# Revised orders of turns on five engines, Lambda by one transpose, and the first chunk's w turned step by step

## The chip, the cores and the metric

The kernel runs on one core of one Trainium2 chip. The metric is the device time of one execution in microseconds (us). The kernel before took 105.9 us, the median of three runs (105.88 to 106.42).

## The reference, cut to what matters

`x` holds 128 sequences of 32 steps with 128 features, and `cond_1024` (here `t`) one row of 128 features per sequence. The block is a conditioned state-space layer and a feed-forward layer:

```python
mod = t @ Wm + bm        # shift_a, scale_a, gate_a, shift_ff, scale_ff, gate_ff
y_mod = _ln(y) * (1 + scale_a) + shift_a
a_y = _s5(y_mod, Lam_re, Lam_im, B_re, B_im, C_re, C_im, D_diag, log_step)
y = y + gate_a * a_y
scale_c, shift_c = split(t @ Wc + bc)
y_norm = _ln(y) * (1 + scale_c) + shift_c
y_mod = y_norm * (1 + scale_ff) + shift_ff
h = gelu(y_mod @ W1 + b1)
return y + gate_ff * (h @ W2 + b2)
```

`_s5` is a linear recurrence over the 32 steps with 32 complex states. Its decay is exp((Lam_re + i Lam_im) exp(log_step)). All data are float32.

## The kernel before, in words

**Tiling.** The 32 steps are cut into `NC` = 8 chunks of `STEPS` = 4 steps. A chunk is a tile of 128 sequences by 512 columns (4 steps of 128 features), and 512 columns of float32 fill one PSUM bank. For each chunk c the work is this:

1. `raw1` and `mean1` on VectorE (DVE) take the statistics of x. `rstd_of(0, c)` on GpSimd (POOL) turns them into a scale and a bias. `norm1(c)` on ScalarE (ACT) writes n1 with them.
2. `turn_n(c)` on TensorE (PE) transposes n1's four steps into the bank `p_t1`. `scale_input(c)` on DVE writes uT from it.
3. `state_inputs`, `state_carried` and `state_outputs` on PE do the recurrence two steps at a time. After each pair `state(c, k)` on DVE reads PSUM and writes the state z, on which the next pair and the outputs wait.
4. `gate_state` and `add_state` on DVE write y1. For chunks 2 to 7 the term D_diag * u comes from POOL, by `shift_x`, `scale_skip` and `add_skip`; for chunks 0 and 1 PE adds it (`early_skip`).
5. `raw2` and `mean2` on DVE and `rstd_of(1, c)` on POOL make the second norm. For chunks 2 to 6, `norm2` (ACT), `scale_w` (DVE) and `shift_w` (POOL) write w. For chunks 0, 1 and 7 DVE writes it alone, by `scale_direct_w` and `shift_direct_w`, one instruction per step.
6. `turn_w(c)` on PE transposes w into the bank `p_t2`. `high_v(c)` on ACT copies it as fp32r into v_hi, and `low_v(c)` on DVE writes the remainder v_lo. For chunk 0 the copy is plain float32 (`v_first`) and there is no remainder.
7. `hidden(f, c)` on PE, for f from 0 to 3, multiplies v by a quarter of W1: for chunks 1 to 7 by three fp32r matmuls, w1_lo with v_hi, w1_hi with v_hi, w1_hi with v_lo; for chunk 0 by one in float32. `gelu(f, c)` on ACT writes h. `feed_forward(f, c)` on PE multiplies it by W2 into the bank `p_y[c % 2]`.
8. `add_ff(c)` on DVE adds y1, and SyncE (SP) stores the result. The last chunk goes in four parts.

**Before the first chunk**, PE multiplies the conditioning by Wm and Wc. DVE computes exp(Lambda * dt) in a long chain of [128, 1] instructions. For it the three rows log_step, Lam_im and Lam_re are loaded into one partition of `lam_rows`, and PE turns each into a column by a matmul with a single 1 (L1037, L1042). `warm` multiplies ones by ones into a free bank.

**What sets the order.** Each engine runs one list, written out by hand and in order, and waits on semaphores. PE's list is at the end of the kernel: the preparation, chunk 0 and 1, then a loop over i from 1 to 6 that takes chunk i's feed-forward together with chunk i + 2's recurrence, and last chunk 7's feed-forward. ACT, DVE and POOL have lists of the same kind with a loop over i. `low_w1` (L570) writes w1_lo = W1 - w1_hi, once, on DVE between `scale_input(3)` and `low_v(1)`; `hidden(0, 1)` waits for it.

**The lists that the change touches**: PE's from L1034, its loop after `hidden(3, i)`; ACT's from L850, with its loop's places of `gelu(1, i)`, `norm2(i + 1)` and `norm1(i + 3)`; DVE's from `state(2, 0)` on; POOL's from `skip_tables()` on. Operations recorded through a helper carry the helper's line: L875 is every transpose, L926, L927 and L911 the recurrence's matmuls, L1026 every `feed_forward` matmul, L286 the power in `rstd_of`, L318 `add_skip`, L354 `shift_w`.

Of the kernel before, what the change touches and what calls it, by code (L numbers as in the profile page):

```python
# [7 lines left out]
ALU = mybir.AluOpType  # L8
# [5 lines left out]
STEPS = 4  # L14
# [19 lines left out]
def conditioned_s5_block(nc, x, cond, Wm, bm, Lam_re, Lam_im, B_re, B_im, C_re, C_im, D_diag,  # L34
# [10 lines left out]
    with ExitStack() as ctx:  # L45
# [55 lines left out]

        lam_rows = sb("lam_rows", [1, 3, 4, P])
        lam = sb("lam", [128, 3])
# [98 lines left out]
        gated_ready, y1_ready = sem("gated_ready"), sem("y1_ready")  # L202
        w_part_ready, w_ready, w_in_psum = sem("w_part_ready"), sem("w_ready"), sem("w_in_psum")
        v_hi_ready, v_lo_ready = sem("v_hi_ready"), sem("v_lo_ready")
        w1_done, h_ready, w2_done = sem("w1_done"), sem("h_ready"), sem("w2_done")
# [17 lines left out]
        def _(sp):  # L223
# [3 lines left out]

            def load_lam(source, k, landed):
                sp.dma_start(lam_rows[:, k, :, :], source.rearrange("(o g p) -> o g p", o=1, g=1)
                             .broadcast_to([1, 4, P])).then_inc(landed, 16)  # L230

            load_lam(log_step, 2, log_step_landed)
            load_lam(Lam_im, 1, lam_landed)
            load_lam(Lam_re, 0, lam_landed)
            load_x(0)
# [26 lines left out]
        def _(pool):  # L262
# [87 lines left out]
            def shift_w(c):  # L350
                if c >= RING:
# [43 lines left out]
            skip_tables()  # L395
            shift_x(2)
            rstd_of(0, 3)
            scale_skip(2)
            rstd_of(1, 1)
            pool.wait_ge(w_ready, 2)  # L400
            add_skip(2)
            shift_x(3)
            scale_skip(3)
            add_skip(3)
            rstd_of(1, 2)
            rstd_of(0, 4)
            for i in range(1, NC):
# [5 lines left out]
                if i + 3 < NC:  # L413
                    shift_x(i + 3)
                if i + 4 < NC:
                    rstd_of(0, i + 4)
                if i + 2 < NC:
                    rstd_of(1, i + 2)

        @block.vector  # L420
        def _(dve):
# [147 lines left out]

            def low_w1():  # L570
                dve.wait_ge(w1_hi_ready, 1)
                dve.tensor_tensor(w1_lo[:, :], w1_sb[:, :], w1_hi[:, :].bitcast(F32), ALU.subtract) \
                   .then_inc(w1_split, 1)

            def split_b2():
# [60 lines left out]
            def shift_direct_w(c):  # L636
# [5 lines left out]
                for j in range(STEPS):  # L642
                    at = slice(j * D, (j + 1) * D)
                    ins = dve.scalar_tensor_tensor(w[:, s, at], w_part[:, s, at], rstd[1][:, c, j:j + 1],  # L644
                                                   shift2[:, :], ALU.mult, ALU.add)
                ins.then_inc(w_ready, 1)

# [68 lines left out]
            state(2, 0)  # L716
            scale_direct_w(1)
            shift_direct_w(1)
            state(2, 1)
            scale_input(3)  # L720
            low_w1()
            low_v(1)
# [3 lines left out]
            mean2(2)  # L726
            raw1(4)
            mean1(4)
            state(3, 0)
            for i in range(1, NC):  # L730
# [8 lines left out]
                if i >= 2 and i + 2 < NC:  # L739
                    state(i + 2, 0)  # L740
                if i + 1 < NC - 1 and i not in (2, 3):
                    scale_w(i + 1)
                if i >= 2 and i + 2 < NC:
                    state(i + 2, 1)
                if i in (2, 3):
                    scale_w(i + 1)
# [14 lines left out]
        def _(act):  # L761
# [16 lines left out]
            def norm2(c):  # L778
# [7 lines left out]
                ins.then_inc(n2_ready, 1)  # L786

            def high_v(c):
                act.wait_ge(w_in_psum, c + 1)
                if c >= RING:  # L790
                    act.wait_ge(w1_done, NF * (c - RING + 1))
                into = v_first[:, :] if c == 0 else v_hi[:, c % RING, :]
                nc.scalar.copy(into, p_t2[:, :]).then_inc(v_hi_ready, 1)  # L793

# [54 lines left out]
            nc.scalar.copy(b2_hi[32:33, :], b2_rows[32:33, :]).then_inc(b2_hi_ready, 1)  # L849
            high_v(0)  # L850
            gelu(0, 0)
# [3 lines left out]
            gelu(3, 0)  # L855
            high_v(1)
            for i in range(1, NC):
                gelu(0, i)
                if i <= 3:
                    gelu(1, i)  # L860
                if i + 1 < NC - 1:
                    norm2(i + 1)
                if i >= 4:
                    gelu(1, i)
                if i + 3 < NC:
                    norm1(i + 3)
# [6 lines left out]
        def _(pe):  # L873
# [17 lines left out]
            def turn_n(c):  # L891
                if c >= 1:
                    pe.wait_ge(uT_ready, c)
                for j in range(STEPS):
                    pe.wait_ge(n1_ready, STEPS * c + j + 1)
                    last = turn(p_t1[:, j * D:(j + 1) * D], n1[:, c % 4, j * D:(j + 1) * D], NB)
                last.then_inc(n_in_psum, 1)

            def turn_w(c):
# [119 lines left out]
            def feed_forward(f, c, js=range(STEPS)):  # L1019
# [3 lines left out]
                for j in js:  # L1023
# [4 lines left out]
                    if ends:  # L1028
# [7 lines left out]
            pe.wait_ge(log_step_landed, 16)  # L1036
            pe.matmul(p_t1[:, 2:3], lam_rows[:, 2, :, :].rearrange("o g p -> o (g p)"), ones[0:1, 0:1],  # L1037
                      start=True, stop=True).then_inc(lam_in_psum, 1)
            warm(p_c, 3)
            pe.wait_ge(lam_landed, 32)  # L1040
            for k in range(2):
                last = pe.matmul(p_t2[:, k:k + 1], lam_rows[:, k, :, :].rearrange("o g p -> o (g p)"),  # L1042
                                 ones[0:1, 0:1], start=True, stop=True)
            last.then_inc(lam_in_psum, 1)
            pe.wait_ge(condT_ready, 1)
            pe.wait_ge(wmod_a_landed, 16)
            modulation_by_feature(p_y[0][:, 0:NB], 0)
            modulation_by_feature(p_y[0][:, NB:2 * NB], D).then_inc(modT_in_psum, 1)
            pe.wait_ge(wmod_landed, 16)
            modulation(p_h[0][:, 0:3 * D], 2 * D, 3 * D, bm_landed).then_inc(mod_b_in_psum, 1)  # L1050
# [19 lines left out]
            state_inputs(0)  # L1070
            state_carried(0)
            pe.wait_ge(cT_plain_ready, 1)
            pe.wait_ge(q_table_ready, 1)
            pe.matmul(p_y[0][:, 2 * D:3 * D], q_table[:, :, :].rearrange("k g p -> k (g p)"), cT[:, :],
                      start=True, stop=True).then_inc(cT_in_psum, 1)
            early_skip(0, [1, 2, 3])
            state_outputs(0)
# [11 lines left out]
            early_skip(1, range(STEPS))  # L1089
            turn_w(0)  # L1090
            state_carried(1)
# [17 lines left out]
            for i in range(1, NC - 1):  # L1109
# [12 lines left out]
                hidden(3, i)  # L1122
                if i == 2:
                    feed_forward(2, i)
                    turn_w(i + 1)
                else:
                    turn_w(i + 1)
                    feed_forward(2, i)
                if i + 3 < NC:
                    turn_n(i + 3)  # L1130
# [38 lines left out]
```

## Time and profile before

| what | value |
|---|---|
| median of 3 runs | 105.9 us (105.88 to 106.42) |
| the profiled execution, own time | 104.86 us |
| its span | 103.1 us, 2061 instructions |
| PE busy | 97.5 us (95%), 667 matmuls |
| PEld (weight loads beside PE) | 84.1 us (82%) |
| DVE busy | 77.2 us (75%) |
| POOL busy | 65.0 us (63%) |
| ACT busy | 54.4 us (53%) |
| granted TensorE clock | 1.00 in every stretch |

A float32 matmul is recorded as two matmuls, a transpose and an fp32r matmul as one. A matmul's recorded length holds its pipeline, so that successive ones overlap; what one costs PE is the distance from its start to the next one's start. A DVE, ACT or POOL instruction's cost is its length or that distance. `[0.76 <-POOL w L354]` behind a row says how long the engine sat idle before it and what ended that.

### The profile page before, as it was taken

Reading aid. Unit: us, or ns where it says so; the run is one execution under the profiler, and the core shown is the slowest. Engines: PE = TensorE matmul, PEld = TensorE weight load, DVE = VectorE, ACT = ScalarE, POOL = GpSimd, SP = SyncE. Lnnn points to the kernel's source line nnn. Section 1 sums busy time; section 2 is a strip of 40 time slices with the busy share of each in tenths; the row PEclk is TensorE's granted clock in tenths of the full one; section 3 lists DMA queues with packets and bytes.
Section 4 is the critical chain, followed back from the end, with each engine's and each line's share of the span. In section 5 each row is a group of like instructions: output and inputs, shape, how many; then the busy total and the mean of one; then the engine's idle time right before and its main releaser. Section 6 shows DMA issues by size and latency. Waiting matters only on the chain.

```text
span 103.1 us, 2061 instructions
## 1 busy us (share of the span) xinstructions
PE 97.5 (95%) x667; PEld 84.1 (82%) x667; DVE 77.2 (75%) x301; ACT 54.4 (53%) x121; POOL 65.0 (63%) x118
## 2 busy tenths in 40 slices
PE   5999899999999999979999999998999999999990
PEld 5887488986777989678978897987898989888880
DVE  5299987998997999999495968957695489807072
ACT  0604927992565252873955495459537352373600
POOL 2975497648594998799979887896959604000000
PEclk9999999999999999999999999999999999999999
DMA  1678980000000000200200020011001100020202
GB/s 31 142 230 244 283 327 20 6 3 3 0 0 0 0 6 3 102 0 0 102 0 6 0 102 0 0 42 66 0 0 56 45 0 0 10 102 0 102 25 76
DMA packets 4537, 5.51 MB, mean 53 GB/s; under 512 B 872, under 2 KB 2350, under 8 KB 4527
## 3 DMA queue, kind: packets, MB, share of 16 engines
q1 hardware_dynamic: 4108, 5.18, 15.3%
q10 hardware_dynamic: 290, 0.20, 0.7%
q8 instruction: 5, 0.08, 0.3%
q14 instruction: 6, 0.04, 0.1%
q0 software_dynamic: 128, 0.00, 0.1%
HBM read 3.29 MB, written 2.10 MB: 52 GB/s over the span
## 4 chain that ended last, share of the span: by engine, by line
PE 53%; POOL 20%; DVE 11%; ACT 6%; DMA 3%; issue 3%; SPq 2%; POOLq 0%; DVEq 0%; ACTq 0%
PE p_y L1026 17%; POOL rstd L286 6%; PE p_t L875 5%; PE p_h L991 5%; PE p_h L995 4%; PE p_h L992 4%; DMA x_sb<-in_x_dram 3%; ACT n L784 3%; POOL x_shifted L301 3%; POOL w L354 2%; POOL skip L318 2%; POOL skip_part L309 2%; PE p_bc L926 2%; PE p_bc L911 2%; DVE raw_stats L446 2%
## 5 line engine op out<-in xcount | busy, mean ns | idle before, releaser
L799 ACT ACTIVATE h<-p_h,b_col 128x512 f32<-128x512 f32 x32 | 21.6, 686 | 26.7 <-PE p_h L995 23.5
L1026 PE MATMUL p_y<-w_sb,h 128*128 128x128 f32 x232 | 30.8, 277 | 0.4 <-ACT h L799 0.3
L1026 PEld LDWEIGHTS p_y<-w_sb,h 128*128 128x128 f32 x232 | 28.2, 192 | 1.6 <-ACT h L799 1.3
L286 POOL TENSOR_TENSOR rstd<-var_eps,minus_half 128x4 f32<-128x4 f32 x16 | 16.7, 1045 | 0.2
L774 ACT ACTIVATE n<-x_sb,norm_bias,rstd 128x128 f32<-128x128 f32 x32 | 13.2, 488 | 1.6 <-POOL norm_bias L291 1.6
L991 PE MATMUL p_h<-v_hi,w_lo 128*128 128x512 f32 x28 | 12.3, 440 | 0.0
L992 PE MATMUL p_h<-v_hi,w_hi 128*128 128x512 f32 x28 | 11.0, 394 | 0.0
L995 PE MATMUL p_h<-v_lo,w_hi 128*128 128x512 f32 x28 | 11.0, 394 | 0.0
L784 ACT ACTIVATE n<-y,norm_bias,rstd 128x128 f32<-128x128 f32 x20 | 8.2, 483 | 2.3 <-POOL norm_bias L291 2.3
L280 POOL TENSOR_SCALAR var_eps<-mean_var 128x4 f32<-128x4 f32 x16 | 3.7, 232 | 8.5 <-DVE mean_var L453 7.8
L318 POOL TENSOR_TENSOR skip<-skip_part,x_shifted 128x512 f32<-128x512 f32 x6 | 7.6, 1271 | 2.1 <-DVE w L644 1.3
L354 POOL TENSOR_TENSOR w<-w_part,shift 128x512 f32<-128x512 f32 x5 | 6.4, 1279 | 3.4 <-DVE w_part L620 3.4
L594 DVE TENSOR_TENSOR z<-p_bc,shift_state 128x128 f32<-128x128 f32 x15 | 4.3, 285 | 5.4 <-PE p_bc L927 3.2
L301 POOL TENSOR_TENSOR x_shifted<-x_sb,skip_shift 128x512 f32<-128x512 f32 x6 | 8.1, 1357 | 0.1
L653 DVE TENSOR_TENSOR v_lo<-p_t,v_hi 128x512 fp32r<-128x512 f32 x7 | 4.8, 685 | 4.0 <-ACT v_hi L793 4.0
L602 DVE TENSOR_TENSOR p_bc<-p_bc,gate_a 128x512 f32<-128x512 f32 x8 | 5.5, 692 | 3.0 <-PE p_bc L954 2.4
L309 POOL TENSOR_TENSOR skip_part<-n,skip_scale 128x512 f32<-128x512 f32 x6 | 7.6, 1274 | 0.0
L446 DVE BATCH_NORM_STATS2 raw_stats<-x_sb 128x6 f32<-128x128 f32 x32 | 7.3, 278 | 0.1
L446 DVE BATCH_NORM_STATS2 raw_stats<-y 128x6 f32<-128x128 f32 x32 | 7.0, 281 | 0.3
L995 PEld LDWEIGHTS p_h<-v_lo,w_hi 128*128 128x128 f32 x28 | 5.3, 188 | 1.3
L453 DVE BATCH_NORM_AGGREGATE mean_var<-raw_stats 128x2 f32<-128x6 f32 x64 | 6.0, 155 | 0.4
L991 PEld LDWEIGHTS p_h<-v_hi,w_lo 128*128 128x128 f32 x28 | 5.3, 189 | 1.2
(223 smaller groups left out, 201.2 us busy)
## 6 DMA issues: line engine op xcount, KB each, us to landing
x_sb<-in_x_dram SPq DMA_DIRECT2D x8, 256.0 KB, 5.4
out_dram<-y SPq DMA_DIRECT2D x7, 256.0 KB, 2.0
w_sb<-in_L_cond_W_dram SPq DMA_DIRECT2D x2, 256.0 KB, 4.9
wmod<-in_L_cond_Wm_dram SPq DMA_DIRECT2D x1, 256.0 KB, 3.6
out_dram<-y SPq DMA_DIRECT2D x4, 64.0 KB, 1.6
wmod<-in_L_cond_Wm_dram ACTq DMA_DIRECT2D x1, 128.0 KB, 2.3
wmod<-in_L_cond_Wc_dram SPq DMA_DIRECT2D x1, 128.0 KB, 3.9
cond_sb<-in_cond_dram ACTq DMA_DIRECT2D x1, 64.0 KB, 1.9
```

What stands on the lines that cost most here:

```text
L286: pool.tensor_tensor(rstd[k][:, c, :], var_eps[k][:, c, :], minus_half[:, :], ALU.pow) \
L301: pool.tensor_tensor(steps(x_shifted[:, s, :]), steps(x_sb[:, c, :]), over_steps(skip_shift), ALU.add) \
L309: pool.tensor_tensor(steps(skip_part[:, s, :]), steps(n1[:, c % 4, :]), over_steps(skip_scale), ALU.mult) \
L318: pool.tensor_tensor(skip[:, s, :], skip_part[:, s, :], x_shifted[:, s, :], ALU.add) \
L446: ins = dve.bn_stats(raw_stats[k][:, c, j, :], src[:, c, j * D:(j + 1) * D])
L774: nc.scalar.activation(n1[:, c % 4, at], x_sb[:, c, at], ACT.Identity, bias=norm_bias[0][:, c, j:j + 1], scale=rstd[0][:, c, j:j + 1]) \
L784: ins = nc.scalar.activation(n2[:, c % RING, at], y1[:, c, at], ACT.Identity, bias=norm_bias[1][:, c, j:j + 1], scale=rstd[1][:, c, j:j + 1])
L799: nc.scalar.activation(h[:, c % 2, f, :], p_h[f % 2][:, :], ACT.Gelu_apprx_tanh, bias=b1_col[:, f:f + 1]).then_inc(h_ready, 1)
L991: pe.matmul(p_h[f % 2][:, :], w1_lo[:, tile], hi, start=True, stop=False)
L992: pe.matmul(p_h[f % 2][:, :], w1_hi[:, tile], hi, start=False, stop=False)
L995: pe.matmul(p_h[f % 2][:, :], w1_hi[:, tile], lo, start=False, stop=True).then_inc(w1_done, 1)
L1026: ins = pe.matmul(ff_bank[:, j * D:(j + 1) * D], h[:, c % 2, f, j * NB:(j + 1) * NB], w2_sb[:, f, :], start=False, stop=ends)
```

## The change

Six things change.

1. Lam_re and Lam_im are loaded into two partitions of `lam_rows`, and one transpose of two rows takes the place of the two matmuls. It stands between the two `modulation_by_feature` calls. Of the `warm` calls beside it three times become one and one. log_step has a row of its own.
2. `state_carried(0)` comes behind the matmul that makes cT from `q_table`, instead of ahead of it.
3. `turn_first_w` takes the place of `turn_w(0)`: it waits for each step of w(0) by itself, and puts steps 0 and 1 into `p_t2` and steps 2 and 3 into `p_y[1]`. `first_v` takes the place of `high_v(0)`: it copies the first half as soon as two steps are turned, and the second half behind it.
4. `low_w1` goes from DVE to POOL, behind `shift_x(2)`.
5. The statistics, norm and transposes of chunk 4 come earlier: `raw_stats_of(0, 4)` and `mean1(4)` on DVE around `shift_direct_w(1)`, `rstd_of(0, 4)` on POOL right behind `add_skip(2)`, `norm1(4)` on ACT ahead of the loop, `turn_n(4)` on PE at i = 1 ahead of `feed_forward(2, 1)` and `turn_w(2)`. `state(2, 1)` goes ahead of `shift_direct_w(1)`. On POOL `rstd_of(1, 2)` goes ahead of `add_skip(3)`.
6. In the loops: `rstd_of(1, i + 2)` ahead of `rstd_of(0, i + 4)` on POOL; `scale_w(i + 1)` behind `state(i + 2, 1)` on DVE for every i; `gelu(1, i)` ahead of `norm2(i + 1)` on ACT for every i; on PE `turn_w(i + 1)` ahead of `feed_forward(2, i)` for every i but 1, where it stands behind it.

```diff
+            load_row(log_step_row[:, :, :], log_step, log_step_landed)
+            load_row(lam_rows[1:2, :, :], Lam_im, lam_landed)
+            load_row(lam_rows[0:1, :, :], Lam_re, lam_landed)
...
         @block.gpsimd
...
+            def low_w1():
+                pool.wait_ge(w1_hi_ready, 1)
+                pool.tensor_tensor(w1_lo[:, :], w1_sb[:, :], w1_hi[:, :].bitcast(F32), ALU.subtract) \
+                    .then_inc(w1_split, 1)
...
             shift_x(2)
+            low_w1()
             rstd_of(0, 3)
             scale_skip(2)
             rstd_of(1, 1)
             pool.wait_ge(w_ready, 2)
             add_skip(2)
+            rstd_of(0, 4)
             shift_x(3)
             scale_skip(3)
+            rstd_of(1, 2)
             add_skip(3)
-            rstd_of(1, 2)
-            rstd_of(0, 4)
             for i in range(1, NC):
...
+                if i + 2 < NC:
+                    rstd_of(1, i + 2)
                 if i + 4 < NC:
                     rstd_of(0, i + 4)
-                if i + 2 < NC:
-                    rstd_of(1, i + 2)
...
         @block.vector
...
+                    if c == 0 and j < STEPS - 1:
+                        ins.then_inc(w_first_ready, 1)
                 ins.then_inc(w_ready, 1)
...
             state(2, 0)
             scale_direct_w(1)
+            state(2, 1)
+            raw_stats_of(0, 4, [0, 1])
             shift_direct_w(1)
-            state(2, 1)
             scale_input(3)
-            low_w1()
+            raw_stats_of(0, 4, [2, 3])
+            mean1(4)
             low_v(1)
             gate_state(2)
             add_state(2)
             raw2(2)
             mean2(2)
-            raw1(4)
-            mean1(4)
             state(3, 0)
...
                     state(i + 2, 0)
-                if i + 1 < NC - 1 and i not in (2, 3):
-                    scale_w(i + 1)
                 if i >= 2 and i + 2 < NC:
                     state(i + 2, 1)
-                if i in (2, 3):
+                if i + 1 < NC - 1:
                     scale_w(i + 1)
...
         @block.scalar
...
+            def first_v():
+                half = 2 * NB
+                act.wait_ge(w_half_in_psum, 1)
+                nc.scalar.copy(v_first[:, 0:half], p_t2[:, 0:half])
+                act.wait_ge(w_in_psum, 1)
+                nc.scalar.copy(v_first[:, half:2 * half], p_y[1][:, 0:half]).then_inc(v_hi_ready, 1)
...
             high_v(1)
+            norm1(4)
             for i in range(1, NC):
                 gelu(0, i)
-                if i <= 3:
-                    gelu(1, i)
+                gelu(1, i)
                 if i + 1 < NC - 1:
                     norm2(i + 1)
-                if i >= 4:
-                    gelu(1, i)
-                if i + 3 < NC:
+                if i >= 2 and i + 3 < NC:
                     norm1(i + 3)
...
         @block.tensor
...
+            def turn_first_w():
+                pe.wait_ge(skip_parts_ready, 1)
+                for j in range(STEPS):
+                    if j < STEPS - 1:
+                        pe.wait_ge(w_first_ready, j + 1)
+                    else:
+                        pe.wait_ge(w_ready, 1)
+                    half_bank = p_t2 if j < 2 else p_y[1]
+                    last = turn(half_bank[:, j % 2 * D:(j % 2 + 1) * D], w[:, 0, j * D:(j + 1) * D], NB)
+                    if j % 2 == 1:
+                        last.then_inc(w_half_in_psum if j == 1 else w_in_psum, 1)
...
-            warm(p_c, 3)
-            pe.wait_ge(lam_landed, 32)
-            for k in range(2):
-                last = pe.matmul(p_t2[:, k:k + 1], lam_rows[:, k, :, :].rearrange("o g p -> o (g p)"),
-                                 ones[0:1, 0:1], start=True, stop=True)
-            last.then_inc(lam_in_psum, 1)
+            warm(p_c, 1)
             pe.wait_ge(condT_ready, 1)
             pe.wait_ge(wmod_a_landed, 16)
             modulation_by_feature(p_y[0][:, 0:NB], 0)
+            pe.wait_ge(lam_landed, 32)
+            turn(p_t2[:, 0:2], lam_rows[:, :, :].rearrange("k g p -> k (g p)"), 2).then_inc(lam_in_psum, 1)
             modulation_by_feature(p_y[0][:, NB:2 * NB], D).then_inc(modT_in_psum, 1)
+            warm(p_c, 1)
...
             state_inputs(0)
-            state_carried(0)
             pe.wait_ge(cT_plain_ready, 1)
             pe.wait_ge(q_table_ready, 1)
             pe.matmul(p_y[0][:, 2 * D:3 * D], q_table[:, :, :].rearrange("k g p -> k (g p)"), cT[:, :],
                       start=True, stop=True).then_inc(cT_in_psum, 1)
+            state_carried(0)
             early_skip(0, [1, 2, 3])
...
-            turn_w(0)
+            turn_first_w()
             state_carried(1)
             turn_n(2)
...
                 hidden(2, i)
                 hidden(3, i)
-                if i == 2:
+                if i == 1:
+                    turn_n(i + 3)
                     feed_forward(2, i)
                     turn_w(i + 1)
                 else:
                     turn_w(i + 1)
                     feed_forward(2, i)
-                if i + 3 < NC:
+                if i >= 2 and i + 3 < NC:
                     turn_n(i + 3)
                 feed_forward(3, i)
```

## Rows read from the trace of the kernel before

**Rows 1.** The page: busy time by engine, and the chain's shares.

```profile
PE 97.5 (95%) x667; PEld 84.1 (82%) x667; DVE 77.2 (75%) x301; ACT 54.4 (53%) x121; POOL 65.0 (63%) x118
...
PE 53%; POOL 20%; DVE 11%; ACT 6%; DMA 3%; issue 3%; SPq 2%; POOLq 0%; DVEq 0%; ACTq 0%
```

**Rows 2.** Chain of waits, one piece: start us, us, what.

```profile
50.11 0.89 PE p_y L1026 x8
```

**Rows 3.** Timeline of PE, 11 to 25 us: start us, us, engine, line, operands, count.

```profile
11.05 1.49 PE L875 MATMUL p_t<-ident,n 128*128 128x128 f32 x4
...
15.51 0.48 PE L1074 MATMUL p_y<-cT,q_table 64*128 64x128 f32 x2
15.93 0.94 PE L971 MATMUL p_bc<-d_diag,uT 128*128 128x128 f32 x6
...
21.28 0.49 PE L926 MATMUL p_bc<-uT,bT 128*128 128x128 f32 x2 [0.20 <-DVE uT L586]
...
23.50 0.66 PE L875 MATMUL p_t<-ident,w 128*128 128x128 f32 x4
...
24.83 1.12 PE L988 MATMUL p_h<-v_first,w_sb 128*128 128x512 f32 x2
```

**Rows 4.** Timeline of PE, 33 to 72 us.

```profile
33.40 0.60 PE L875 MATMUL p_t<-ident,w 128*128 128x128 f32 x4
...
43.28 0.40 PE L995 MATMUL p_h<-v_lo,w_hi 128*128 128x512 f32 x1
44.43 0.65 PE L875 MATMUL p_t<-ident,w 128*128 128x128 f32 x4 [0.76 <-POOL w L354]
...
47.67 0.40 PE L995 MATMUL p_h<-v_lo,w_hi 128*128 128x512 f32 x1
...
53.96 0.40 PE L995 MATMUL p_h<-v_lo,w_hi 128*128 128x512 f32 x1
...
57.12 0.47 PE L991 MATMUL p_h<-v_hi,w_lo 128*128 128x512 f32 x1
...
70.47 0.39 PE L911 MATMUL p_bc<-z,carry 128*128 128x128 f32 x2
71.15 1.16 PE L1026 MATMUL p_y<-w_sb,h 128*128 128x128 f32 x8 [0.29 <-ACT h L799]
```

**Rows 5.** Timeline of POOL, 27 to 53 us.

```profile
27.24 0.23 POOL L280 TENSOR_SCALAR var_eps<-mean_var 128x4 f32<-128x4 f32 x1 [0.97 <-DVE mean_var L453]
...
33.17 1.27 POOL L318 TENSOR_TENSOR skip<-skip_part,x_shifted 128x512 f32<-128x512 f32 x1 [1.32 <-DVE w L644]
34.40 1.72 POOL L301 TENSOR_TENSOR x_shifted<-x_sb,skip_shift 128x512 f32<-128x512 f32 x1
...
38.76 0.23 POOL L280 TENSOR_SCALAR var_eps<-mean_var 128x4 f32<-128x4 f32 x1
...
40.66 0.23 POOL L280 TENSOR_SCALAR var_eps<-mean_var 128x4 f32<-128x4 f32 x1
...
43.10 1.28 POOL L354 TENSOR_TENSOR w<-w_part,shift 128x512 f32<-128x512 f32 x1 [0.62 <-DVE w_part L620]
45.72 0.23 POOL L280 TENSOR_SCALAR var_eps<-mean_var 128x4 f32<-128x4 f32 x1
...
52.77 1.30 POOL L354 TENSOR_TENSOR w<-w_part,shift 128x512 f32<-128x512 f32 x1 [0.69 <-DVE w_part L620]
```

**Rows 6.** Timeline of DVE, 17 to 47 us.

```profile
17.90 0.70 DVE L602 TENSOR_TENSOR p_bc<-p_bc,gate_a 128x512 f32<-128x512 f32 x1 [0.54 <-PE p_bc L948]
...
31.95 1.14 DVE L644 SCALAR_TENSOR_TENSOR w<-w_part,rstd,shift 128x128 f32<-128x128 f32 x4 [0.74 <-POOL rstd L286]
...
33.80 1.19 DVE L572 TENSOR_TENSOR w_lo<-w_sb,w_hi 128x512 fp32r<-128x512 f32 x1
...
45.93 0.66 DVE L653 TENSOR_TENSOR v_lo<-p_t,v_hi 128x512 fp32r<-128x512 f32 x1
```

**Rows 7.** Timeline of ACT, the copy of chunk 0's v.

```profile
24.19 0.58 ACT L793 COPY v_first<-p_t 128x512 f32<-128x512 f32 x1 [1.03 <-PE p_t L875]
```

More of the change, by code:

```diff
@@ L99, in conditioned_s5_block @@
         gate_ff = sb("gate_ff", [NB, D])
-        lam_rows = sb("lam_rows", [1, 3, 4, P])
+        log_step_row = sb("log_step_row", [1, 4, P])
+        lam_rows = sb("lam_rows", [2, 4, P])
         lam = sb("lam", [128, 3])
@@ L203, in conditioned_s5_block @@
         w_part_ready, w_ready, w_in_psum = sem("w_part_ready"), sem("w_ready"), sem("w_in_psum")
+        w_first_ready, w_half_in_psum = sem("w_first_ready"), sem("w_half_in_psum")
         v_hi_ready, v_lo_ready = sem("v_hi_ready"), sem("v_lo_ready")
@@ L226, in load_x, with load_row @@
                   .then_inc(x_landed[c], 16)
[L228 to L234, printed above, removed]
+            def load_row(row, source, landed):
+                sp.dma_start(row, source.rearrange("(o g p) -> o g p", o=1, g=1).broadcast_to([1, 4, P])) \
+                  .then_inc(landed, 16)
+            load_row(log_step_row[:, :, :], log_step, log_step_landed)
+            load_row(lam_rows[1:2, :, :], Lam_im, lam_landed)
+            load_row(lam_rows[0:1, :, :], Lam_re, lam_landed)
             load_x(0)
@@ L568, in multiply_by_q @@
                                          c_q[0:R, 0:1], other_q[:, :, :], ALU.mult, ALU.add).then_inc(q_table_ready, 1)
[L570 to L573, printed above, removed]
             def split_b2():
@@ L791, in high_v @@
                     act.wait_ge(w1_done, NF * (c - RING + 1))
-                into = v_first[:, :] if c == 0 else v_hi[:, c % RING, :]
-                nc.scalar.copy(into, p_t2[:, :]).then_inc(v_hi_ready, 1)
+                nc.scalar.copy(v_hi[:, c % RING, :], p_t2[:, :]).then_inc(v_hi_ready, 1)
             def gelu(f, c):
@@ L849, in _ @@
             nc.scalar.copy(b2_hi[32:33, :], b2_rows[32:33, :]).then_inc(b2_hi_ready, 1)
-            high_v(0)
+            first_v()
             gelu(0, 0)
@@ L1036, in _ @@
             pe.wait_ge(log_step_landed, 16)
-            pe.matmul(p_t1[:, 2:3], lam_rows[:, 2, :, :].rearrange("o g p -> o (g p)"), ones[0:1, 0:1],
+            pe.matmul(p_t1[:, 2:3], log_step_row[:, :, :].rearrange("o g p -> o (g p)"), ones[0:1, 0:1],
                       start=True, stop=True).then_inc(lam_in_psum, 1)
-            warm(p_c, 3)
-            pe.wait_ge(lam_landed, 32)
-            for k in range(2):
-                last = pe.matmul(p_t2[:, k:k + 1], lam_rows[:, k, :, :].rearrange("o g p -> o (g p)"),
-                                 ones[0:1, 0:1], start=True, stop=True)
-            last.then_inc(lam_in_psum, 1)
+            warm(p_c, 1)
             pe.wait_ge(condT_ready, 1)
```

## The prediction

> **What bounds the kernel now.** I read the page's busy times and its chain first. PE is busy 95% of the span, but the chain that ended last is only 53% PE; 20% of it is POOL, an engine that is busy 63% of the time [rows 1]. So two limits alternate, and I had to find where PE really stops. For that I took the timeline of PE and compared starts. A stretch without waits gives the prices: eight records of `feed_forward` take 0.89 us [rows 2], so a float32 matmul of 128 columns (two records) costs 0.22 and the four transposes of a turn (four records) 0.44; an fp32r matmul of 512 columns costs 0.23 (its neighbours in `hidden` start that far apart). Every distance above these is a hole.
>
> The larger holes are these. At 11.05 the four transposes of n1(0) take 1.49 instead of 0.44, since each waits for ACT; the matmul with `q_table` occupies 15.51 to 15.93, 0.42 instead of 0.22; at 21.28 PE waits for uT(1); from the start of `turn_w(0)` at 23.50 to `hidden(0, 0)` at 24.83 there are 1.33 us with 1.10 of work (two turns and one carried matmul) [rows 3]. At i = 1 the last matmul of `hidden(3, 1)` starts at 43.28 and should end at 43.51, and w(2) lets PE go on at 44.43: a hole of 0.92, the largest behind the start. At i = 2, `hidden(3, 2)` leaves PE free at 53.96 + 0.23 = 54.19. At i = 4, 70.47 to 71.15 is 0.68 for 0.22, a hole of 0.46 that ACT's gelu ended [rows 4].
>
> The hole at 43.51 has its cause in POOL's list, not in PE's. POOL idles for 0.97 ahead of 27.24 and 1.32 ahead of 33.17, and between these and 43.10 it works nearly without a pause until it writes w(2) [rows 5]. So from 27 to 54 us POOL sets the pace, and behind that PE does.
>
> **The change part by part.** The sum is made against the profiled execution, 104.86 us of its own with a span of 103.1. The median of the runs is 105.9, 1.04 more; I carry the difference in us over to it.
>
> *Lambda, warm.* Four short records of PE go, one transpose comes, and one warm matmul of three goes. I cost this at nothing: PE waits for n1(0) at 11.05 with about 1 us of cover (1.49 against 0.44 [rows 3]), and the loads keep their order on SP. If the transpose came late, DVE's Lambda chain would be late by as much. Bounds: 0.1 gained, 0.4 lost (a transpose group's price, should the load be waited for).
>
> *cT ahead of the carry.* The 0.42 us for `q_table` now stand where PE waits for z(0, 0), so `early_skip` starts up to 0.3 us earlier, and DVE, which idled 0.54 at 17.90 for the outputs of chunk 0 [rows 6], starts as much earlier. Against that z(0, 1) comes 0.1 to 0.3 later, and with it mean1(1), n1(1) and turn_n(1), which PE and uT(1) also need. Between a gain of 0.3 and none I take 0.1 at w(0).
>
> *First w in halves.* PE gets nothing from single steps: when it comes to the turn at 23.50, DVE has had w ready for a moment, because `early_skip(1)` stands in front. What is gained is ACT's copy: 0.58 for 512 columns [rows 7] becomes two, of which the first runs beside the second pair of transposes. With half of 0.58 plus a fixed part, 0.35 to 0.4 each, v is there about 0.15 earlier, and the PE hole of 0.23 mostly goes. ACT has nothing else queued then. Bounds: 0.23 gained, 0.1 lost (two fixed parts).
>
> Both gains (0.25 at `hidden(0, 0)`) end soon: the next thing PE needs, w(1), hangs on POOL.
>
> *low_w1 on POOL.* DVE loses 1.19 us [rows 6]. On POOL the nearest row is the add of two 128x512 SBUF tiles, 1.27 at 33.17 [rows 5]. POOL is free at 27.24 - 0.97 = 26.27, about 0.1 earlier now; with 1.27 and a gap it ends at 27.45, so `rstd_of(0, 3)` starts 0.2 later than before. Queued behind it are `scale_skip(2)` and `rstd_of(1, 1)`, and for the latter DVE waits at 31.95 (0.74, ended by POOL's rstd [rows 6]). w(1) thus comes 0.2 later, at 33.29 instead of 33.09. PE turned it at 33.40 [rows 4] and arrives some 0.1 earlier: PE goes on 0.05 earlier than before. `state(2, 1)` and half of chunk 4's statistics fill DVE's 0.74 and cost nothing there. Bounds for `low_w1`: 1.19 and 1.72, the slowest POOL instruction of this size [rows 5].
>
> *Chunk 4 early.* `rstd_of` costs POOL 1.90 (38.76 to 40.66). From 33.17 to 38.76 POOL did `add_skip(2)`, `shift_x(3)`, `scale_skip(3)`, `add_skip(3)`: 5.59 us. Now `rstd_of(0, 4)` comes in (+1.90), `add_skip(3)` goes behind (-1.27), and `shift_x(3)` no longer runs beside DVE's `low_w1`, so 1.30, as the add of the same form at 52.77, instead of 1.72 (-0.42) [rows 5]: 5.80. `rstd_of(1, 2)` starts at 33.37 + 5.80 = 39.17, 0.41 later than before, and w(2) is written at 43.10 + 1.28 + 0.41 = 44.79. But PE has `turn_n(4)` and `feed_forward(2, 1)` to do first: 43.51 - 0.05 + 0.44 + 0.89 = 44.79. The hole of 0.92 is gone, though w(2) is later. ACT has n1(4) done by 38.1 (POOL's rstd by 36.5, four steps on ACT), and h(2, 1) no longer waits behind `norm1(4)`.
>
> Next late is v_lo(2): on DVE it stands behind chunk 3's second statistics, which follow w_part(2), so it starts 0.41 later than 45.93, at 46.34, and ends at 47.0 [rows 6]. PE needs it for the third matmul of `hidden(0, 2)`, before at 47.67 [rows 4], now possible at 46.7, so at 47.05. **PE stands 0.62 ahead.**
>
> *rstd(1) ahead of rstd(0).* At i = 1 POOL now waits for mean2(3) (46.34) where before it did `rstd_of(0, 5)` first, from 45.72. Before, POOL was free for w(3) at 52.77 - 0.69 = 52.08, 6.36 after 45.72 [rows 5]; now at 46.4 + 6.36 = 52.76, and w(3) is there at 54.06, as before. PE arrives at 54.19 - 0.62 = 53.57 and waits 0.5. Then turn_w 0.44, feed_forward 0.89, turn_n 0.44, feed_forward 0.89: `hidden(0, 3)` at 56.77, against 57.12 [rows 4]. **0.35 ahead.** From here POOL catches up: its work for one i is 52.77 - 43.10 - 0.69 = 8.98, while PE took 10.0 with its waits from 47.67 to the same matmul of i = 3 (57.12 + 0.55).
>
> *gelu(1, i) ahead of norm2.* The 0.46 at 70.47 goes [rows 4]; norm2(5) starts about as before, since its rstd comes earlier. `scale_w` behind the second `state` costs nothing: POOL idles 0.69 there (at 52.77 [rows 5]).
>
> Sum: -0.35 - 0.46 = **-0.81**. The profiled execution would take 104.05 with a span of 102.3, and the median 105.1.
>
> One rule weighs on the POOL part. The row shows DVE's subtraction of two SBUF tiles taking 1.19 while POOL's x_shifted beside it took 1.72, against 1.30 for the add of the same form at 52.77 [rows 5, 6]. The Trainium skill, "SBUF — State Buffer", section "Who interferes with whom", says that a DVE instruction with two SBUF inputs contends with a GpSimd instruction that reads SBUF. The trace agrees (1.72 against 1.30). By that rule the 0.42 comes back only if no such DVE instruction stands beside the new places; without it the sum would be -0.39.
>
> **The rivals.** *A, PE alone bounds.* If POOL comes out ahead (w(3) and v_lo(2) in time), the holes of 0.92 and 0.46 go, and the 0.25 won at the start stays: 1.4 to 1.6, so 104.3 to 104.5. For it: PE's 95%. Against it: POOL's list between 27 and 54 us has grown by `low_w1`, and its 0.97 of idle time doesn't hold that.
>
> *B, POOL gives it all back.* DVE work on POOL slows both: `low_w1` takes 1.72 (+0.45) and `shift_x(3)` stays at 1.72 (+0.42), all on the chain to w(3): -0.81 + 0.87 = +0.06, 105.96. For it: the row at 34.40. Against it: beside the new places DVE reads PSUM or has one input. The Trainium skill, "Perfetto Trace Analysis", section "Optimizing Scalar/DVE Operations", says that moving work between DVE and GpSimd might not help since they share a read port. The trace bears it out for one pair of instructions.
>
> *C, slower.* No POOL row writes fp32r. If POOL's subtraction to fp32r runs as several passes, `low_w1` holds up `rstd_of(0, 3)`, `rstd_of(1, 1)`, w(1), and everything to w(3) by the full excess. It decides from 1.27 + 0.81 = 2.1 us on; two passes (2.54) give 106.4, three (3.81) 107.6. Against it: POOL's 512-column rows lie within 1.27 and 1.72 whatever they compute.
>
> *D, it does not do what it says:* the first w's halves and cT's place gain nothing. The sum has nothing of them behind w(1), so it stays.
>
> **How the numbers follow.** The forecast, with D in it, has 0.50, from -0.4 to -1.15 (POOL's terms 0.3 either way); A 0.17; B 0.20; C 0.13. A measurement tells 0.5%, 0.53 us, from no change. Faster by more: 0.41 of the forecast and A, 0.58. Within: 0.09 of the forecast and 0.19 of B, 0.28. Slower: C and the rest of B, 0.14. The range 104.1 to 106.0 leaves out C, the end of B and A's far end.
>
> **What would show it.** Right: no hole ahead of the turn of w(2), one of about 0.5 ahead of w(3)'s, one of 0.3 at the third matmul of `hidden(0, 2)`, none at i = 4; `low_w1` on POOL near 1.27; `hidden(0, 0)` some 0.25 earlier. Wrong: `low_w1` over 2 us (C), x_shifted at 1.7 again (B), w(3) without a wait (A), or matmuls that cost PE more than the prices above, which no term holds.

## The result, and the profile after

The kernel after takes 104.68 us (median; 104.49 to 104.98), the kernel before beside it 106.12 (105.88 to 106.42): ratio 0.987 [0.983, 0.991]. In twelve more runs (e2 below) it is 104.83, against 106.07 for 35 runs of the kernel before beside them, ratio 0.994 [0.990, 0.998]; twelve further runs of the kernel before (e1) have a median of 105.62. So the gain is 1.44, 1.24 or 0.79 us by medians, and about 0.6 by the last ratio. The ratios leave out runs more than 1.5% above the fastest of their kernel, the medians keep them; this decides here, since the kernel before spreads from 104.73 to 107.17 and the kernel after from 104.49 to 105.33. The forecast was 105.1.

The two profiled executions tell another story: 104.86 us before and 104.98 after, spans 103.1 and 103.2. The page after, against [rows 1]:

```profile
PE 98.0 (95%) x662; PEld 84.3 (82%) x662; DVE 77.2 (75%) x300; ACT 54.4 (53%) x122; POOL 66.1 (64%) x119
...
PE 56%; POOL 23%; DVE 11%; issue 4%; ACT 3%; POOLq 0%; DVEq 0%
```

POOL's share of the chain went up, not down. PE at the start, after; first what stands ahead of the stretch of [rows 3]:

```profile
5.85 0.26 PE L882 MATMUL p_t<-ident,lam_rows 2*128 2x2 f32 x1
...
7.48 1.49 PE L889 MATMUL p_h<-wmod,condT 128*128 128x384 f32 x2
8.76 1.46 PE L891 MATMUL p_h<-rows,ones 128*128 128x384 f32 x2
10.15 0.27 PE L882 MATMUL p_y<-ident,b_parts 64*128 64x64 f32 x1
...
12.33 0.60 PE L882 MATMUL p_t<-ident,n 128*128 128x128 f32 x4
12.86 0.43 PE L1078 MATMUL p_y<-other_turned,b_parts 64*128 64x64 f32 x2
...
15.66 0.49 PE L930 MATMUL p_bc<-z,carry 128*128 128x128 f32 x2
...
23.86 0.38 PE L882 MATMUL p_y<-ident,w 128*128 128x128 f32 x2
...
24.76 1.13 PE L1007 MATMUL p_h<-v_first,w_sb 128*128 128x512 f32 x2
```

The two records at 7.48 take 1.28 us to the next row, 0.64 each. In the profile of before the same two stand like this:

```profile
6.38 0.49 PE L887 MATMUL p_y<-condT,wmod 128*128 128x128 f32 x2
...
7.38 0.81 PE L882 MATMUL p_h<-wmod,condT 128*128 128x384 f32 x2
8.02 0.81 PE L884 MATMUL p_h<-rows,ones 128*128 128x384 f32 x2
...
12.64 0.40 PE L1061 MATMUL p_y<-other_turned,b_parts 64*128 64x64 f32 x2
```

There they stand 0.64 apart, 0.32 each. In every profile of this case PE starts at half pace and doubles it at some moment, by 6.4 us in the one of before and at about 10.1 in the one of after; the ratio is that of the clock's two levels, 1.2 and 2.4 GHz, though the granted clock reads 1.00 in both stretches. In this profile of after, PE no longer waits for n1(0): from its four transposes to the next row it is 0.53 (12.33 to 12.86), where it was 1.59 (11.05 [rows 3] to 12.64). So I count from the first matmul behind n1(0), `other_turned` (12.64 before, 12.86 after), wherever I compare the lists.

PE at the holes, after, against [rows 4]:

```profile
43.56 0.40 PE L1014 MATMUL p_h<-v_lo,w_hi 128*128 128x512 f32 x1
43.79 0.60 PE L882 MATMUL p_t<-ident,n 128*128 128x128 f32 x4
...
45.14 0.66 PE L882 MATMUL p_t<-ident,w 128*128 128x128 f32 x4
...
47.35 0.50 PE L1014 MATMUL p_h<-v_lo,w_hi 128*128 128x512 f32 x1 [0.15 <-DVE v_lo L658]
...
54.76 0.66 PE L882 MATMUL p_t<-ident,w 128*128 128x128 f32 x4 [0.61 <-POOL w L356]
...
57.39 0.48 PE L1010 MATMUL p_h<-v_hi,w_lo 128*128 128x512 f32 x1
...
70.81 0.39 PE L930 MATMUL p_bc<-z,carry 128*128 128x128 f32 x2
71.04 1.06 PE L1045 MATMUL p_y<-w_sb,h 128*128 128x128 f32 x8
...
73.94 0.40 PE L1014 MATMUL p_h<-v_lo,w_hi 128*128 128x512 f32 x1
74.48 0.66 PE L882 MATMUL p_t<-ident,w 128*128 128x128 f32 x4
```

The holes ahead of w(2) and at 70.5 are gone, as forecast. The one ahead of w(3) has grown to 0.78 (53.75 + 0.23 to 54.76), and there is a new one of 0.31 ahead of w(5) (73.94 + 0.23 to 74.48). POOL after, against [rows 5]:

```profile
26.48 1.32 POOL L361 TENSOR_TENSOR w_lo<-w_sb,w_hi 128x512 fp32r<-128x512 f32 x1
...
36.88 1.30 POOL L303 TENSOR_TENSOR x_shifted<-x_sb,skip_shift 128x512 f32<-128x512 f32 x1
...
46.81 0.23 POOL L282 TENSOR_SCALAR var_eps<-mean_var 128x4 f32<-128x4 f32 x1 [0.49 <-DVE mean_var L461]
...
51.91 1.55 POOL L320 TENSOR_TENSOR skip<-skip_part,x_shifted 128x512 f32<-128x512 f32 x1
53.42 1.28 POOL L356 TENSOR_TENSOR w<-w_part,shift 128x512 f32<-128x512 f32 x1
```

### The profile page after: what moved, and what is told of

Its sections match the earlier page's. It is cut to its first block, busy times and chain, and to the rows that moved or that the text cites. A ratio compares the mean times of both kernels' runs of the same rounds, so it can differ in the third digit from the quotient of the medians.

```text
span 103.2 us, 2053 instructions
## 1 busy us (share of the span) xinstructions
PE 98.0 (95%) x662; PEld 84.3 (82%) x662; DVE 77.2 (75%) x300; ACT 54.4 (53%) x122; POOL 66.1 (64%) x119
## 4 chain that ended last, share of the span: by engine, by line
PE 56%; POOL 23%; DVE 11%; issue 4%; ACT 3%; POOLq 0%; DVEq 0%
PE p_y L1045 16%; POOL rstd L288 7%; PE p_t L882 5%; PE p_h L1010 5%; PE p_h L1011 4%; PE p_h L1014 4%; POOL skip_part L311 4%; PE p_bc L886 4%; POOL w L356 3%; POOL x_shifted L303 2%; DVE w_part L623 2%; DVE w L647 2%; PE p_bc L1045 2%; PE p_bc L930 2%; PE p_h L889 2%
## 5 line engine op out<-in xcount | busy, mean ns | idle before, releaser
L930 PE MATMUL p_bc<-z,carry 128*128 128x128 f32 x30 | 6.0, 282 | 0.4 <-DVE z L597 0.4
```

## The experiments

Each kernel was run twelve times. "Doubles" is when PE's pace doubles in the one profiled execution of each, read from the distances of its records; then starts in us.

| kernel | median (range) | ratio to before | profile: own time | doubles | `other_turned` | `hidden(0, 3)` | `hidden(0, 5)` |
|---|---|---|---|---|---|---|---|
| e1 before | 105.62 (104.73 to 107.05) | 0.998 [0.993, 1.004] | 106.45 | 11.4 | 14.11 | 58.68 | 78.53 |
| e2 after | 104.83 (104.51 to 105.33) | 0.994 [0.990, 0.998] | 104.94 | 10.1 | 12.82 | 57.38 | 77.07 |
| e3 front only | 104.88 (104.74 to 105.35) | 0.994 [0.990, 0.998] | 104.92 | 8.2 | 12.66 | 57.17 | 77.02 |
| e4 lists only | 104.76 (104.50 to 106.89) | 0.995 [0.990, 1.000] | 106.77 | 12.6 | 14.63 | 59.17 | 78.89 |
| e5 more warm | 104.71 (104.55 to 105.76) | 0.994 [0.989, 0.998] | 104.58 | 5.4 | 12.47 | 56.98 | 76.72 |
| e6 no warm | 104.90 (104.60 to 105.39) | 0.997 [0.992, 1.001] | 104.94 | 10.5 | 12.78 | 57.36 | 77.08 |
| e7 rstd(0) first | 104.40 (104.27 to 105.09) | 0.990 [0.986, 0.994] | 104.81 | 10.2 | 12.89 | 57.50 | 76.91 |
| e8 low_w1 later | 105.48 (105.21 to 105.98) | 1.001 [0.996, 1.005] | 105.43 | 9.7 | 12.62 | 57.84 | 77.57 |
| e9 turn only | 104.97 (104.74 to 105.71) | 0.998 [0.993, 1.002] | 104.74 | 7.7 | 12.47 | 56.99 | 76.81 |
| e10 warm cut | 105.44 (104.91 to 106.25) | 0.998 [0.993, 1.002] | 105.15 | 9.8 | 12.80 | 57.36 | 77.22 |
| e11 front, gelu | 104.88 (104.72 to 105.34) | 0.995 [0.991, 0.999] | 104.92 | 9.7 | 12.62 | 57.17 | 77.04 |
| e12 low_w1 on DVE | 104.54 (104.30 to 105.12) | 0.992 [0.987, 0.996] | 104.87 | 10.2 | 12.89 | 57.59 | 77.00 |

**e1 and e2: the two kernels once more, for their spread and a second profile.**

> The kernel before, unchanged, profiled once more. The two profiles at hand have the same span (103.1 before, 103.2 after) although the timed runs differ by 1.4 us, and in the one of before PE's records come at full pace from 6.4 us on, in the one of after only from 10.4. Theory 'pace': the profile of before is an execution with an early rise of PE's pace, its timed runs have the late one. Then this profile, if its own time is near 106, shows PE's records at the slow distance (about 0.21 per 128-column record) until after 10 us and w(1) and w(2) 0.5 us or more later than in the first profile. Rival 'place': the late pace belongs to the change's new front, and before has the early one in every execution; then this profile repeats the first one (full pace from 6.4) also at 106.

> The changed kernel, unchanged, profiled once more: 104.5 to 105.0. Theory 'pace': if its profile has the early rise, its span is 102.3 or less (the forecast's -0.8 against before's first profile); with the late rise 102.7 to 103.2 again. Rival 'place': the late rise again, always.

The kernel before falls into groups: of its 47 runs on the chip of e1 to e4 16 took 104.73 to 104.93, the others 105.59 to 107.13. The profiled execution that the prediction used, 104.86, belonged to the first group. That of e1 shows the other:

```profile
5.85 1.01 PE L1042 MATMUL p_t<-ones,lam_rows 1*128 1x1 f32 x4
6.79 0.80 PE L887 MATMUL p_y<-condT,wmod 128*128 128x128 f32 x2
...
8.66 1.49 PE L882 MATMUL p_h<-wmod,condT 128*128 128x384 f32 x2
9.94 1.49 PE L884 MATMUL p_h<-rows,ones 128*128 128x384 f32 x2
11.36 0.32 PE L875 MATMUL p_y<-ident,b_parts 64*128 64x64 f32 x1
...
13.58 0.60 PE L875 MATMUL p_t<-ident,n 128*128 128x128 f32 x4
14.11 0.43 PE L1061 MATMUL p_y<-other_turned,b_parts 64*128 64x64 f32 x2
```

PE is at half pace until 11.4 and reaches n1(0) at 13.58 instead of 11.05 [rows 3]. The cover of about 1 us is used up, and everything behind is 1.5 to 1.6 later (`hidden(0, 3)` 58.68 against 57.12 [rows 4], own time 106.45 against 104.86). That is theory 'pace'. e2 rises as late as the first profile of after (10.1) and ends like it; e3, with the same front, rises at 8.2.

**e3 and e4: the front of PE's list alone (Lambda, warm), and all the rest alone.** e3 is the kernel before with the hunks of the change's first point, e4 the kernel after with the old front.

> The kernel before with the change's first part alone (Lambda by one transpose, its place, the warm matmuls three to one and one). Theory 'orders' (as predicted: the front is worth nothing, the lists behind it carry the gain): 0.0 against before, within 0.3 us. Theory 'front': the front carries half of the gain or more: 0.7 us or more faster than before.

> The changed kernel with the front of before (two matmuls for Lambda ahead of the modulation, three warm matmuls). Theory 'orders': 1.1 to 1.6 us faster than before, as the whole change. Theory 'front': at most 0.7 us faster than before.

The front alone brings the median from 106.07 to 104.88 and takes away every run above 105.35. The rest alone has a median as low, 104.76, where theory 'orders' had it. But seven of its twelve runs fall into the early group (104.50 to 104.83) and decide that median; the other five took 105.43 to 106.89, and the profiled one, 106.77, has the late start (`other_turned` at 14.63). Of the 117 runs of the kernel before that stand beside e1 to e12, 36 were early (up to 105.09); by that share seven or more of twelve come up in about 4% of cases. So I take the median of e4 for luck, which isn't shown. What sets the front apart is that the late runs are gone. What the rest does is seen among the early runs, whose fastest go from 104.73 and 104.74 (e1, e3) to 104.51 and 104.50 (e2, e4): about 0.25. From `other_turned` to the start of PE's last row it is 87.00 us in the profile of before, 87.11 in e1, 87.03 in e3, and with the lists 86.90 in that of after and in e2, 86.92 in e4 (that row starts at 99.64 in the profile of before, 99.69 in e3, 99.76 in the one of after). By traces the lists are worth 0.1 to 0.2.

**e5 and e6: the last warm taken four times, and both left out.**

```diff
-            warm(p_c, 1)
+            warm(p_c, 4)
```

> The changed kernel with three more warm matmuls behind the second modulation_by_feature, which gives its preparation on PE the time that before's had at the slow pace (3 x 0.43 us). Theory 'PE time' (the front gains because PE reaches turn_n(0) in time even where its pace doubles only after 10 us): the gain is lost in most executions, median 105.3 to 106.3, spread over 1 us again, and in a profile with a late rise turn_n(0) starts at 13 or later, not at 12.3. Rival 'Lambda' (the single transpose, or its place, is what gains): median 104.8, as the changed kernel.

> The changed kernel without the two warm matmuls around the modulation. Theory 'PE time': PE gets 0.4 to 0.9 us more of cover; the same median or up to 0.3 us less (104.5 to 104.8), and in a profile with a late rise turn_n(0) starts at about 11.5 and n1(0) at 10.5 instead of 10.8. Rival 'activity' (the warm matmuls bring the rise): PE's pace doubles later than 10.4 us, median 105.2 or more.

Theory 'PE time' failed: the median is 104.71, 0.6 under its range, where rival 'Lambda' put it; seven of the twelve runs took 104.55 to 104.72, five 105.34 to 105.76. By an estimate from rows, three calls of 0.42 each at half pace (7.06 to 7.48 in the profile of after) bring the first 384-column matmul of a late execution to 8.75, no earlier than in e1 (8.66), and still the median keeps its gain. So PE time at half pace isn't the whole of it. Without warm nothing moves that these runs can tell. What decides when the pace doubles is not settled by them.

**e9 and e10: the two halves of the front, each on the kernel before.** e9 has Lambda's transpose at the old place with warm still three times; e10 is:

```diff
-            warm(p_c, 3)
+            warm(p_c, 1)
```

> The kernel before with Lambda's two rows in two partitions and one transpose at the old place in PE's list; warm stays three times and nothing else moves. Theory PE time (the front costs PE some 0.8 us less at the slow pace, 4 records of 1.01 against 0.19, and that is all): gains about half of what the whole front does, median 105.3 to 105.5, the spread a little smaller. Rival, the two matmuls with a single 1 are what matters (they cost most of the front's PE time or delay the rise): median 104.95 or less, spread under 0.7, the pace doubled before 11 us in the profile. Rival, place or warm matters: 105.9 or more.

> The kernel before with warm once in place of three times; Lambda's two matmuls stay. Theory PE time: 4 records of about 0.5 us less at the slow pace, so gains like the transpose alone or more: median 105.0 to 105.4. Rival, the two matmuls with a single 1: no gain, median 105.8 to 106.2 and the spread as wide as before (104.8 to 107.1).

At half pace Lambda's four records cost 0.94 (5.85 to 6.79 in e1), the transpose 0.19 (5.85 to 6.04, after); two warms less save 0.85, since Lambda's records begin at 5.00 in e10 instead of 5.85:

```profile
5.00 1.01 PE L1042 MATMUL p_t<-ones,lam_rows 1*128 1x1 f32 x4
```

Both halves took away the latest runs: of 35 runs of the kernel before beside them 25 took more than 105.71, the slowest of e9, and 13 more than 106.25, the slowest of e10. The median of e9 fell below the range of 'PE time' (104.97 against 105.3 to 105.5), that of e10 lies at the edge of its range (105.44 against 105.4). That hints that the matmuls with a single 1 cost more than their PE time, by a later rise of the pace perhaps (7.7 against 9.8 in one profile each). It isn't shown: two sets of runs of the unchanged kernel differ by 0.45 in their medians (105.62 and 106.07), and the ratios of e9 and e10 to before both include 1.

**e7: on POOL rstd(0, i + 4) ahead of rstd(1, i + 2) again.**

```diff
-                if i + 2 < NC:
-                    rstd_of(1, i + 2)
                 if i + 4 < NC:
                     rstd_of(0, i + 4)
+                if i + 2 < NC:
+                    rstd_of(1, i + 2)
```

> The changed kernel with one step of the lists undone: in POOL's loop rstd_of(0, i + 4) is ahead of rstd_of(1, i + 2) again. Theory 'POOL idles' (with rstd(1) first POOL waits 0.5 us for mean2 at i = 1 and 0.4 at i = 3, and w(3) and w(5) are late by that): w(3) written 0.4 to 0.5 us earlier, hidden(0, 3) 0.4 earlier, the end 0.3 to 0.5 earlier: 104.3 to 104.5. Rival 'norm2 late' (the order is needed, since norm2(i + 2) waits for rstd(1) at the end): w(5) no earlier, the end as in the changed kernel or later, 104.8 or more.

This is the fastest kernel, 0.43 under the kernel after by medians and 0.24 by the fastest runs (104.27, 104.51), with its slowest run at 105.09. From `other_turned` to PE's last row it is 86.67, 0.23 less than in the kernel after. The number is that of 'POOL idles', the way there isn't: w(3) isn't earlier, but w(5) is. PE of e7 at i = 4, then its POOL at i = 2 and i = 4:

```profile
74.04 0.40 PE L1014 MATMUL p_h<-v_lo,w_hi 128*128 128x512 f32 x1
74.28 0.66 PE L882 MATMUL p_t<-ident,w 128*128 128x128 f32 x4
```

```profile
51.57 1.27 POOL L320 TENSOR_TENSOR skip<-skip_part,x_shifted 128x512 f32<-128x512 f32 x1
53.53 1.28 POOL L356 TENSOR_TENSOR w<-w_part,shift 128x512 f32<-128x512 f32 x1 [0.69 <-DVE w_part L623]
...
70.95 1.27 POOL L320 TENSOR_TENSOR skip<-skip_part,x_shifted 128x512 f32<-128x512 f32 x1 [0.17 <-POOL skip_part L311]
72.91 1.31 POOL L356 TENSOR_TENSOR w<-w_part,shift 128x512 f32<-128x512 f32 x1 [0.69 <-DVE w_part L623]
```

The turn of w(5) follows the matmul ahead of it without a hole. From `hidden(0, 4)` to `hidden(0, 5)` PE needs 10.20 us before, 10.02 after (67.09 to 77.11), and 9.71 in e7 (67.20 to 76.91).

**e11: the front, and of the lists only gelu(1, i) ahead of norm2(i + 1).**

```diff
                 gelu(0, i)
-                if i <= 3:
-                    gelu(1, i)
+                gelu(1, i)
                 if i + 1 < NC - 1:
                     norm2(i + 1)
-                if i >= 4:
-                    gelu(1, i)
```

> The kernel before with the first part of the change (Lambda, warm) and with gelu(1, i) ahead of norm2(i + 1) for every i; no other list changes. The predicted term: the hole of 0.46 at 70.5 us goes and nothing takes it back, so the time is 0.4 to 0.46 under that of the first part alone: median 104.4 to 104.5, hidden(0, 5) at 76.5 on the scale where it was 77.0. Rival: norm2(5) starts a gelu later and w(5) becomes late by as much, a new hole ahead of turn_w(5) of 0.3 to 0.5: median 104.8 to 104.9.

No gain at all against e3, and not for the reason that the rival gave either: w(5) is written at 72.20 as in e3 (72.18). PE and then DVE of e11 at i = 4:

```profile
70.76 1.06 PE L1024 MATMUL p_y<-w_sb,h 128*128 128x128 f32 x8
72.31 0.72 PE L952 MATMUL p_bc<-cT_pair,z 64*128 64x128 f32 x8 [0.49 <-DVE z L595]
```

```profile
70.75 1.31 DVE L621 TENSOR_TENSOR w_part<-n,scale 128x512 f32<-128x512 f32 x1 [0.61 <-ACT n L785]
71.98 0.28 DVE L595 TENSOR_TENSOR z<-p_bc,shift_state 128x128 f32<-128x128 f32 x1
```

The hole at gelu closes and opens again 1.5 us later: `state_outputs(6)` waits for z, and z stands behind `scale_w(5)` on DVE. That takes 1.31 instead of 0.69 (43.04, after) beside POOL's `add_skip(6)`, and ends 0.55 behind it, as in e3 (POOL at 71.51 and 71.49, DVE at 72.06 and 72.03). The change's other order on DVE, `scale_w` behind the second `state`, is what lets PE keep the gain.

**e8 and e12: low_w1 elsewhere.** In e8 it stands on POOL behind `rstd_of(1, 1)`, otherwise as after. e12 is e7 with `low_w1` on DVE again, behind `mean1(4)`.

> The changed kernel with low_w1 on POOL behind rstd_of(1, 1) instead of behind shift_x(2), where POOL idles 1.32 us for w(1). Theory 'POOL chain' (low_w1's place delays w(1), w(2) and w(3)): w(1) 0.45 us earlier, w(2) 0.4, the third matmul of hidden(0, 2) 0.4 earlier, the end 0.3 to 0.5 earlier: 104.3 to 104.5. Rival 'PE only' (behind i = 3 PE sets the end, whatever POOL did before): the same end, 104.8.

> The changed kernel with rstd(0, i + 4) ahead of rstd(1, i + 2), as in the run before that did this alone, and with low_w1 back on DVE, ahead of low_v(1). Theory, POOL's chain bounds up to w(3): rstd(0, 3) starts 1.3 earlier, rstd(1, 1) and with it w(1) some 0.45 earlier, v_lo(2) and hidden(0, 2) 0.3 earlier, median 104.1. Rival, DVE gives it back: low_v(1) comes 1.2 later and with it gate_state(2), w(2), v_lo(2), and x_shifted(3) on POOL runs beside low_w1 again (1.7 instead of 1.3): median 104.4 or more.

POOL, DVE and PE of e8:

```profile
31.86 1.27 POOL L361 TENSOR_TENSOR w_lo<-w_sb,w_hi 128x512 fp32r<-128x512 f32 x1
```

```profile
31.98 2.08 DVE L647 SCALAR_TENSOR_TENSOR w<-w_part,rstd,shift 128x128 f32<-128x128 f32 x4
```

```profile
34.12 0.66 PE L882 MATMUL p_t<-ident,w 128*128 128x128 f32 x4 [0.54 <-DVE w L647]
```

The four DVE instructions that write w(1) take 2.08 beside `low_w1`; they took 1.14 alone [rows 6]. PE waits for w(1), and the run is 0.65 slower than the kernel after, which neither theory had. The Trainium skill, "SBUF — State Buffer", section "Who interferes with whom", says that a DVE instruction with two SBUF inputs contends with a GpSimd instruction that reads SBUF. Here that is 0.94 us on DVE and nothing on POOL.

In e12 `low_w1` on DVE, with no wide POOL instruction beside it, takes this:

```profile
34.74 0.66 DVE L574 TENSOR_TENSOR w_lo<-w_sb,w_hi 128x512 fp32r<-128x512 f32 x1
```

Before it took 1.19, beside `x_shifted` [rows 5, 6]. w(1) came 0.25 earlier on DVE (32.27 against 32.52 in e7), but PE turned it at 33.71 as in e7 (33.72): PE itself bounds there. 104.54 against 104.40 in e7 is within what these runs tell apart, so between these two places of `low_w1` there is nothing to gain. The theory's 104.1 was missed, and the rival's cost isn't there: `x_shifted(3)` took 1.30 (37.03).

## Why the prediction was right in its number and wrong in its reason

*Lambda, warm: at nothing.* **This step failed.** It was worked out in an execution in which the pace had doubled by 6.4 us; there the cover of 1 us is real, and e3's profile ends as that of before does (104.92 against 104.86). In most executions of the kernel before there is no cover, by their times and by the one that was profiled (e1). There the new front saves PE 1.18 us at half pace, read at the same matmul with the pace not yet doubled (8.66 in e1, 7.48 after), and e3 shows the median 1.19 lower. That these two agree may be chance: the runs start at different paces, and e5 kept its median with that time given back. The bound of "0.1 gained" came from the same single execution.

*The difference to the median, carried over.* Wrong with it: the 1.04 us between the profile of before and its median were the late start, which the change itself takes away. The forecast was -0.81 for both; the profile went +0.12, the median -0.79 to -1.44. That the time still fell into the forecast range is luck: the front, which the sum held at nothing, made up for lists that brought 0.25 at most of their 0.81.

*cT ahead of the carry, and the halves.* Right: counted from `other_turned`, `hidden(0, 0)` is 0.29 earlier (11.90 against 12.19), forecast 0.25. ACT's second half begins 0.26 behind the first:

```profile
24.06 0.37 ACT L794 COPY v_first<-p_t 128x256 f32<-128x256 f32 x1 [0.32 <-PE p_t L882]
24.32 0.38 ACT L796 COPY v_first<-p_y 128x256 f32<-128x256 f32 x1
```

The price is there too: `state_carried(0)` is 0.3 later. The 0.42 of the `q_table` matmul is still there (15.24 to 15.66 in the profile of after); it moved and didn't close.

*low_w1 on POOL.* 1.32 us against 1.27: right; `x_shifted(3)` took 1.30 again, so the 0.42 came back. That refutes C and both terms of B. DVE's w(1) is 0.3 later (19.62 behind `other_turned`, 19.31 before), forecast 0.2; with `low_w1` elsewhere it isn't (19.36 in e8).

*Chunk 4 early.* Right: the hole ahead of w(2) is gone and v_lo(2) is late next; PE stands 0.57 ahead at the third matmul of `hidden(0, 2)` (34.49 behind `other_turned` after, 35.06 in e3), forecast 0.62, and the wait there is 0.31 (46.81 + 0.23 to 47.35), forecast 0.3.

*w(3) as before.* Wrong by 0.42: POOL starts w(3) 40.56 behind `other_turned`, 40.14 in e3. mean2(3) came some 0.2 later than forecast (46.81, of which 0.22 is the later start, against 46.4), and `add_skip(4)`, beside DVE's `scale_w(3)`, took 1.55 instead of 1.27. That contention is B's mechanism at a place where I hadn't looked. `scale_w(3)` stood behind the second `state` before, too; what moved is `add_skip(4)`. Before, it began first (50.80 against 51.47), kept its 1.27, and DVE paid (1.15 instead of 0.69). Now it begins 0.65 behind `scale_w(3)`, and both are longer.

```profile
51.26 1.06 DVE L623 TENSOR_TENSOR w_part<-n,scale 128x512 f32<-128x512 f32 x1
```

So PE waits 0.78 instead of 0.5, and `hidden(0, 3)` is level with before (44.53 against 44.51 in e3) instead of 0.35 ahead. In e7 norm2(3) and with it `scale_w(3)` come later, so `add_skip(4)` begins first again (51.57, 1.27), DVE pays, and w(3) is no earlier:

```profile
51.91 1.47 DVE L623 TENSOR_TENSOR w_part<-n,scale 128x512 f32<-128x512 f32 x1 [0.50 <-ACT n L787]
```

*gelu ahead of norm2: -0.46.* Mis-sized: 0.18 was kept (10.02 against 10.20). `scale_w` behind `state`, which I had put at nothing, is what the term needs (e11). The 0.69 that I had read as room on POOL is POOL waiting for `scale_w` itself. What makes w(5) late is POOL's list: `add_skip(6)` ends 59.57 behind `other_turned` after, 58.79 before, and `scale_w(5)` beside it ends 0.55 or 0.56 later in both, at whatever time it began:

```profile
71.45 1.53 DVE L623 TENSOR_TENSOR w_part<-n,scale 128x512 f32<-128x512 f32 x1
```

With POOL's old order `add_skip(6)` ends at 59.33, `scale_w(5)` takes 1.22, and the interval shrinks by 0.49 (e7).

*The rivals.* A is refuted (w(3) waits). B's size fits the lists best, and its mechanism is there, but at other instructions than it named: their -0.81 came to between -0.1 and -0.25. No rival had the front in it.

What stays open: when the pace doubles, and so which part of the front's gain is PE time and which an earlier rise. In the fourteen profiles the moment lies between 5.4 and 12.6 us; none with the new front, with more, less or the same warm, shows it later than 10.5, but one profile each doesn't tell a cause from chance.

## What to carry to other kernels

Look at the spread of the runs before trusting one profile: a term that costs nothing in a quick execution can be the whole gain in the others, so work its cover out for the slow start too. A hole that closes counts only if the next wait behind it, on every engine, is worked out as well; gelu's order was worth 0.0, 0.18 or 0.49 depending on two orders elsewhere. When an instruction with two SBUF inputs moves on DVE, or a wide one on POOL, look at what the other engine does beside its new place, and at which of the two begins first.

## What was not expected of the hardware

- In all fourteen profiles PE runs at half pace for the first 5 to 13 us, and its records alone show it (0.64 us per 384-column record, then 0.32); the granted clock reads 1.00 all along.
- One DVE subtraction of two SBUF tiles took 0.66 us alone (e12) and 1.19 beside POOL's `x_shifted`, which took 1.72 instead of 1.30 [rows 5, 6]: each slowed the other, and DVE's had begun first. Where POOL's began first, only DVE paid: 2.08 for 1.14 in e8, 1.15 to 1.53 for the 0.69 of `scale_w` beside `add_skip` (w(3) before and in e7, w(5) before, after, in e3, e7 and e11), while POOL kept 1.26 or 1.27. In those seven rows `scale_w` ended 0.54 to 0.56 behind `add_skip`.
- POOL's subtraction to fp32r costs 1.27 to 1.32, as much as its float32 add.
